# First layer of a four-layer graph network: normalization and residual addition on GpSimd, scaling on ScalarE

## What was changed

ScalarE no longer normalizes x in the first layer: GpSimd does, with four `tensor_scalar` on 128x128, and the relu is taken by ScalarE when it keeps the transposed tile. VectorE no longer multiplies and adds into x: ScalarE writes the scaled product into a tile `at_s` (in the place of x + b0), and GpSimd adds that to x. The bias b0 + 0.5 is a product of TensorE, `ones2` by `b0_rows` (its high and its low part in two rows), ahead of the projection, in the same PSUM bank; VectorE makes `b0_rows` in the preparation. VectorE multiplies the denominator straight out of PSUM. GpSimd's power of the degrees goes from the first layer to the second step of the recurrence. The waits follow from this: the aggregation of a group now waits for the scaled copy of the one before (`a_at`).

```diff
@@ -91,7 +91,8 @@
         c0 = sb("c0", [P, 2])
-        b0row = sb("b0row", [P, P])
+        b0row = sb("b0row", [P, P + 2])
+        b0_rows = sb("b0_rows", [P, P + 2], F32R)
         ab = sb("ab", [P, 1])
...
@@ -364,19 +365,30 @@
 
-            def x_plus_b(g, b, _):
-
-                pool.wait_ge(w_small, 16 * len(W_SMALL))
-                pool.wait_ge(x_ld[b], (g - b) * 8 + 16)
-                back(pool, a_x1, g - 1)
-                pool.tensor_tensor(xb_s[:, b], x_all[:, g], bcast(b0row[:, :]), ALU.add).then_inc(a_xb, 1)
+            def normalize_x(g, b, _):
+
+                pool.wait_ge(ln_nmr, g + 1)
+                back(pool, a_T, g - 1)
+                for j in range(GW):
+                    last = pool.tensor_scalar(h_s[:, b, j], x_all[:, g, j], rstd[:, b, j:j + 1], nmr[:, b, j:j + 1],
+                                              ALU.mult, ALU.add)
+                last.then_inc(ln_h, 1)
+
+            def add_attended(g, b, _):
+
+                pool.wait_ge(a_at, g + 1)
+                pool.tensor_tensor(x_all[:, g], x_all[:, g], at_s[:, b], ALU.add).then_inc(a_x1, 1)
 
             def deg_pow(g, b, _):
 
                 pool.wait_ge(a_s3, g * 2 + 1)
                 pool.tensor_tensor(deg[:, g], deg[:, g], half[:, :], ALU.pow).then_inc(d_pow, 1)
 
-            sweep((1, [(-1, x_plus_b), (4, ln_pow(A_PH)), (-3, deg_pow)]), (1, [(4, ln_pow(B_PH))]))
+            sweep((1, [(4, ln_pow(A_PH)), (3, normalize_x), (-3, add_attended)]), (1, [(4, ln_pow(B_PH))]))
+
+            def deg_pow_in_second_step(g, b, l):
+                if l == 1:
+                    deg_pow(g, b, l)
 
...
@@ -402,7 +414,7 @@
 
-            sweep((STEPS, [(0, h_minus_n)]), (1, [(-4, add_b2), (2, ln_pow(D_PH)), (-7, once(pow_e)), (-15, once(lambda g: pow_e(1)))]))
+            sweep((STEPS, [(0, h_minus_n), (0, deg_pow_in_second_step)]), (1, [(-4, add_b2), (2, ln_pow(D_PH)), (-7, once(pow_e)), (-15, once(lambda g: pow_e(1)))]))
             pool.wait_ge(d_HT, NG)
...
@@ -482,6 +494,18 @@
                     return
+                dve.wait_ge(w_small, 16 * len(W_SMALL))
+                dve.tensor_scalar(b0row[:, 0:P], b0row[:, 0:P], 0.5, None, ALU.add)
+                dve.memset(b0row[:, P:P + 2], 0.0).then_inc(p_b0, 1)
+                dve.wait_ge(p_b0, 1)
+                dve.tensor_copy(b0_rows[:, :], b0row[:, :]).then_inc(p_b0, 1)
+                dve.wait_ge(p_b0, 2)
+                dve.tensor_tensor(b0row[:, :], b0row[:, :], b0_rows[:, :].bitcast(F32), ALU.subtract).then_inc(p_b0, 1)
+                dve.wait_ge(p_b0, 3)
+                dve.tensor_scalar(b0_rows[:, :], b0_rows[:, :].bitcast(F32), ident[:, 0:1], None, ALU.mult).then_inc(p_b0, 1)
+                dve.wait_ge(p_b0, 4)
+                dve.scalar_tensor_tensor(b0_rows[:, :], b0row[:, :], ident[:, 1:2], b0_rows[:, :].bitcast(F32),
+                                         ALU.mult, ALU.add).then_inc(p_b0, 1)
                 for k in range(TB):
...
@@ -530,7 +554,6 @@
                     dve.tensor_tensor(ckq[rows], ps[rows, 5, col:col + 1], bias[rows], ALU.add)
-                dve.tensor_scalar(b0row[:, :], b0row[:, :], 0.5, None, ALU.add)
                 last = dve.tensor_tensor(ce[:, :], ps[:, 5, 128:256], ce[:, :], ALU.add)
...
@@ -561,21 +584,14 @@
                 den = small[:, b, 2].rearrange("p (k j) -> p k j", j=2)
-                dve.tensor_copy(den, agg[:, :, :, P])
+                back(dve, a_at, g - 1)
+                dve.tensor_tensor(den, agg[:, :, :, P], ef[:, g].rearrange("p (k j) -> p k j", j=2), ALU.mult).then_inc(a_s1, 1)
                 dve.tensor_scalar(deg[:, g].rearrange("p (k j) -> p k j", j=2), agg[:, :, :, P + 1], 1.0, None,
                                   ALU.add).then_inc(a_s3, 1)
-                dve.wait_ge(a_s3, 2 * g + 1)
-                dve.tensor_tensor(small[:, b, 2], small[:, b, 2], ef[:, g], ALU.mult).then_inc(a_s1, 1)
                 dve.wait_ge(a_s1, g + 1)
                 dve.reciprocal(small[:, b, 3], small[:, b, 2]).then_inc(a_s2, 1)
                 dve.wait_ge(a_s2, g + 1)
                 dve.tensor_tensor(small[:, b, 4], small[:, b, 3], ef[:, g], ALU.mult).then_inc(a_s3, 1)
-                dve.wait_ge(a_s3, 2 * g + 2)
-                dve.wait_ge(a_xb, g + 1)
-                for j in range(GW):
-                    last = dve.scalar_tensor_tensor(x_all[:, g, j], ps[:, 4 + j // 2, (j % 2) * 256:(j % 2) * 256 + P],
-                                                    small[:, b, 4, j:j + 1], xb_s[:, b, j], ALU.mult, ALU.add)
-                last.then_inc(a_x1, 1)
 
...
@@ -810,8 +826,17 @@
                     back(act, a_proj, g - 1)
-                dst = flat(hT_s[:, b]) if layer == 0 else hT_all[:, g]
-                act.activation(dst, ps[:, 0], ACT.Copy).then_inc(a_hT, 1)
+                dst, step = (flat(hT_s[:, b]), ACT.Relu) if layer == 0 else (hT_all[:, g], ACT.Copy)
+                act.activation(dst, ps[:, 0], step).then_inc(a_hT, 1)
+
+            def scale_attended(g, b, _):
+
+                act.wait_ge(a_s3, 2 * g + 2)
+                back(act, a_x1, g - 1)
+                for j in range(GW):
+                    last = act.activation(at_s[:, b, j], ps[:, 4 + j // 2, (j % 2) * 256:(j % 2) * 256 + P], ACT.Copy,
+                                          scale=small[:, b, 4, j:j + 1])
+                last.then_inc(a_at, 1)
 
...
@@ -840,7 +865,7 @@
 
-            sweep((1, [(2, prepare), (0, keep_adjT), (1, lambda g, b, _: keep_T(g, b, 0)), (0, exps), (3, ln_apply(A_PH, h_s, free_h))]),
+            sweep((1, [(2, prepare), (0, keep_adjT), (1, lambda g, b, _: keep_T(g, b, 0)), (-2, scale_attended), (0, exps)]),
                   (1, [(1, lambda g, b, _: keep_T(g, b, 1)), (3, aggregated), (3, ln_apply(B_PH, h_s, free_h))]))
...
@@ -1069,16 +1094,20 @@
                 back(pe, a_Y, g - 1)
-                for j in range(GW):
-                    o = (j % 2) * 256
-                    last = pe.matmul(ps[:, 2 + 4 * b + j // 2, o:o + P + 2], hT_s[:, b, j], W0e[:, :], start=True, stop=True)
+                if isinstance(g, int) and g == 0:
+                    pe.wait_ge(p_b0, 5)
+                for k in range(2):
+                    bank = ps[:, 2 + 4 * b + k].rearrange("p (j e) -> p j e", e=256)[:, :, 0:P + 2]
+                    pe.matmul(bank, ones2[:, :], bcast(b0_rows[:, :], 2), start=True, stop=False)
+                    for j in range(2):
+                        last = pe.matmul(bank[:, j], hT_s[:, b, 2 * k + j], W0e[:, :], start=False, stop=j == 1)
                 last.then_inc(a_proj, 1)
 
             def aggregate(g, b, _):
 
                 pe.wait_ge(a_Y, g + 1)
                 pe.wait_ge(a_adjT, g + 1)
-                back(pe, a_x1, g)
+                back(pe, a_at, g)
                 for j in range(GW):
```

More of the change, by code:

```diff
@@ L160, in build @@
         p_ahi = sem("prep_act_high")
-        p_ce = sem("prep_output_bias")
+        p_ce, p_b0 = sem("prep_output_bias"), sem("prep_first_bias")
         dve_met, pool_met, sp_met = sem("vector_waits_met"), sem("gpsimd_waits_met"), sem("sync_waits_met")
@@ L172, in build @@
         a_proj, a_exp, a_Y, a_agg = sem("a_projected"), sem("a_exps"), sem("a_Y"), sem("a_aggregated")
-        a_edges, a_xb, a_s1, a_s2, a_s3 = sem("a_edges"), sem("a_xb"), sem("a_den"), sem("a_rden"), sem("a_scale")
+        a_edges, a_at, a_s1, a_s2, a_s3 = sem("a_edges"), sem("a_attended"), sem("a_den"), sem("a_rden"), sem("a_scale")
         a_x1 = sem("a_x1")
@@ L221, in build @@
         W_SMALL = [(r_qb, qb_in.partition_broadcast(P)), (r_kb, kb_in.partition_broadcast(P)),
-                   (ab[:, :], ab_in.partition_broadcast(P)), (b0row[:, :], b0_in.partition_broadcast(P)),
+                   (ab[:, :], ab_in.partition_broadcast(P)), (b0row[:, 0:P], b0_in.partition_broadcast(P)),
                    (b2row[:, :], b2_in.partition_broadcast(P)), (ce[:, :], fpb_in.partition_broadcast(P))]
@@ L227, in build @@
         out_dram = out.rearrange("(g j) n d -> n g j d", j=GW)
-        adj_s, h_s, hT_s, adjT_s, xb_s = work[0], work[1], work[2], work[3], work[4]
+        adj_s, h_s, hT_s, adjT_s, at_s = work[0], work[1], work[2], work[3], work[4]
         gate_r, gate_z, pre_n, cand_n, diff, _, new_h = work
```

## What the kernel has to compute

```python
h = jnp.maximum(_layernorm(x, axis=-1), 0.0)
# first layer, hidden = h, mask = adj
h = jnp.einsum('bnd,ed->bne', hidden, W_w) + W_b
e = h @ a_w[:Dh];  f = h @ a_w[Dh:]
u = mask * jnp.exp(e[:, :, None] + f[:, None, :] + a_b[0])
a = u / jnp.sum(u, axis=2, keepdims=True)
x = x + jnp.einsum('bnm,bmd->bnd', a, h)
# second layer: 5 steps of a gated recurrence over A = (adj != 0)
# third layer: relu((D^-1/2 (adj + I) D^-1/2 h) W2^T + b2)
# fourth layer: attention with 8 heads and a sigmoid; each is added to x
```

## Where the time went without the edit

| what | value |
|---|---|
| median of three runs | 956.06 us |
| profiled execution, its own time | 955.69 us |
| span of its trace | 953.9 us |
| busy over the span: TensorE, VectorE, ScalarE, GpSimd | 92%, 79%, 82%, 69% |
| busy from 48 to 72 us: TensorE, VectorE, ScalarE, GpSimd | 17.54, 21.92, 23.80, 19.55 of 24.00 us |
| granted TensorE clock from 48 to 72 us | 1.00 |
| GpSimd: x + b0, 128x512 (L372), mean of 16 | 1,271 ns |
| GpSimd: power -1/2 of 128x4 for the normalizations (L364), mean of 48 | 1,036 ns |
| GpSimd: power -1/2 of the degrees, 128x4 (L377), mean of 16 | 1,046 ns |
| VectorE: scaled addition to x, 128x128 (L576), 40 to 95 us, mean of 52 | 345 ns |
| TensorE: projection, 128x130 (L1074), 40 to 95 us, mean of 112 | 275 ns |

### One profiled run, no edit

One profiled execution on the slowest core, in us unless ns is written; L12 is line 12 of the kernel. 1 busy time (PEld: TensorE's weight loads), 2 busy tenths in 40 slices (PEclk: granted clock), 3 DMA queues, 4 the chain that ended last, 5 costly groups with the idle time before them and its releaser, 6 DMA issues.

```text
span 953.9 us, 18631 instructions
## 1 busy us (share of the span) xinstructions
PE 876.8 (92%) x5433; PEld 760.7 (80%) x5433; DVE 754.1 (79%) x2717; ACT 779.1 (82%) x1581; POOL 654.2 (69%) x560
## 2 busy tenths in 40 slices
PE   4677689999999999999999977779999999999997
PEld 3666568888888888888888866658888888888886
DVE  4798967666666666666669999988999999999885
ACT  3799787777777777777776647989999999999996
POOL 3387525555555655656556756679999999999896
PEclk9999999999999999999999989999999999999999
DMA  7241000000000000000000012110100111011100
GB/s 211 67 128 39 2 1 1 1 1 1 1 1 1 1 1 1 1 1 2 1 1 1 22 35 73 53 36 16 49 26 26 28 33 43 27 27 28 32 22 23
DMA packets 48138, 25.36 MB, mean 27 GB/s; under 512 B 2851, under 2 KB 47606, under 8 KB 48038
## 3 DMA queue, kind: packets, MB, share of 16 engines
q1 hardware_dynamic: 46768, 23.44, 8.6%
q10 hardware_dynamic: 1078, 0.53, 0.2%
q0 software_dynamic: 192, 0.20, 0.1%
HBM read 18.92 MB, written 4.19 MB: 24 GB/s over the span
## 4 chain that ended last, share of the span: by engine, by line
PE 46%; POOL 26%; DVE 10%; issue 10%; ACT 7%; DMA 1%; SPq 1%; DVEq 0%; POOLq 0%; ACTq 0%
POOL edges L418 13%; PE ps L1105 11%; PE ps L1107 11%; PE ps L1106 11%; PE ps L1158 6%; POOL gT_all L411 6%; POOL edges L411 6%; PE ps L1137 4%; ACT work L787 3%; DVE bn L448 2%; ACT work L833 1%; DVE mv L454 1%; DMA hT_all<-in_L_gnn_fc_w 1%; DVE gT_all L583 1%; ACT hT_all L914 1%
## 5 line engine op out<-in xcount | busy, mean ns | idle before, releaser
L386 POOL TENSOR_TENSOR work<-hT_all,work 128x512 f32<-128x512 f32 x80 | 120.9, 1511 | 174.2 <-ACT work L879 174.2
L1105 PE MATMUL ps<-split,gru_w 128*128 128x512 f32 x480 | 195.2, 407 | 1.4 <-DVE split L596 1.4
L1107 PE MATMUL ps<-split,gru_w 128*128 128x512 f32 x480 | 188.1, 392 | 0.0
L1106 PE MATMUL ps<-split,gru_w 128*128 128x512 f32 x480 | 187.2, 390 | 0.0
L418 POOL TENSOR_TENSOR edges<-edges,small 128x512 f32<-128x512 f32 x128 | 140.0, 1094 | 0.0
L1250 PE MATMUL ps<-hT_all,edges 128*128 128x128 f32 x1024 | 135.8, 276 | 0.0
L390 POOL TENSOR_TENSOR work<-work 128x512 f32<-128x512 f32 x80 | 129.4, 1618 | 6.3
L1250 PEld LDWEIGHTS ps<-hT_all,edges 128*128 128x128 f32 x1024 | 125.6, 192 | 1.0
L619 DVE SCALAR_TENSOR_TENSOR work<-ps,gate_b,work 128x512 f32<-128x512 f32 x80 | 60.1, 751 | 72.1 <-ACT work L871 72.0
L596 DVE TENSOR_TENSOR split<-hT_all,split 128x512 fp32r<-128x512 f32 x80 | 72.5, 907 | 51.2 <-ACT split L854 51.2
L1107 PEld LDWEIGHTS ps<-split,gru_w 128*128 128x128 f32 x480 | 90.1, 188 | 20.6
(11 more groups left out here) (171 smaller groups left out, 2275.1 us busy)
## 6 DMA issues: line engine op xcount, KB each, us to landing
gT_all<-in_adj SPq DMA_DIRECT2D x32, 256.0 KB, 2.9
x_all<-in_x SPq DMA_DIRECT2D x16, 256.0 KB, 3.3
work<-in_adj SPq DMA_DIRECT2D x16, 256.0 KB, 2.7
out_x<-x_all SPq DMA_DIRECT2D x16, 256.0 KB, 2.3
gru_w<-split SPq DMA_DIRECT2D x64, 4.0 KB
gru_w<-gru_w SPq DMA_DIRECT2D x64, 4.0 KB
hT_all<-in_L_gnn_fp_w ACTq DMA_DIRECT2D x1, 512.0 KB, 8.6
hT_all<-in_L_gnn_fc_w SPq DMA_DIRECT2D x1, 512.0 KB, 8.9
```

The costliest lines, as they stand in the source:

```text
L386: pool.tensor_tensor(flat(diff[:, b]), hT_all[:, g], flat(cand_n[:, b]), ALU.subtract).then_inc(c_d, 1)
L1105: pe.matmul(ps[:, bank], hi, split[:, b, src], start=start, stop=False)
L1106: pe.matmul(ps[:, bank], lo, split[:, b, src], start=False, stop=False)
L1107: return pe.matmul(ps[:, bank], hi, split[:, b, src + 1], start=False, stop=stop)
```

## A guess before measuring

ScalarE was taken to bound the first layer's steady groups at 3.99 us, VectorE the last at 4.15 us; a 3.55 us period saves 0.4 us in some twelve groups: 956.1 - 4.8 = 951.3 us, range 947.5 to 955.5.

## Measured

The kernel needs nearly the same time, 0.44% less.

The changed kernel takes 953.36 us, the median of eleven runs (951.18 to 956.61). The kernel before, run beside it, takes 957.91 us (eleven runs, 955.24 to 959.70). The ratio is 0.9956 with a 95% interval of 0.9943 to 0.9969, so the change wins 4.2 us, 0.44% (3.0 to 5.5 us by the interval); the two medians differ by 4.6 us. The forecast was 951.3 us, a gain of 4.8 us.

The account below looks back on a forecast made before the run.

Parts of the forecast that it names:

- the same amount in each of twelve groups: First layer's steady groups: new period 3.55 us, so some twelve groups save 0.4 us each, 4.8 us.
- ScalarE falls from 3.99 to about 3.5 us a group: First layer, ScalarE: loses four normalizations (1.65 us a group), gains four scaled copies out of PSUM (1.14 us).
- GpSimd needs 3.3 to 3.6 us a group: First layer, GpSimd: power about 1.04 us, addition 1.27 to 1.62 us, four normalizations 0.8 to 1.0 us.
- The case in which I saw the kernel slower: GpSimd pays about 0.45 us per 128x128 normalization: group 4.46 us, kernel about 962 us; slower had chance 0.07.
- The ends of the layer save nothing: Last three groups: ScalarE's second-layer normalizations beside the scaling, about 5 us a group, give back what VectorE saves; saving nothing.
- The powers of the degrees cost nothing in the recurrence: Degrees' powers moved to the recurrence, where TensorE is the bound and GpSimd idles: nothing.
- TensorE rises to 3.3 us a group and stays under the bound: First layer, TensorE: 2.9 us a group plus two products of 260 columns, 0.2 us each by estimate: 3.3 us.
- Preparing b0 on VectorE costs nothing: Preparation: VectorE makes b0 while it waits for weights: nothing.

## Review

### Why the total was right and its parts were not

**Main cause of the outcome.** The change swaps one full engine for another. Before, ScalarE's work made a group of 3.99 us. After, GpSimd's does: one power (1.02 us), four normalizations (1.75 us) and one addition (1.27 us), laid end to end with no idle time, give 3.97 us (the records add up to 4.04 us, as they overlap a little). In the steady groups nothing is won. The 4.2 us come from the ends of the layer: about 1.6 us at the start (0.62 to the first aggregation, 0.98 in groups 0 to 4), 0.56 us in groups 8 to 12 and 2.23 us behind the last group, while ScalarE's double work in groups 12 to 15 gives 0.60 us back. That is 3.8 us; the other 0.4 us are small differences elsewhere, most of them (0.3 us) behind the first layer. An experiment stands behind the 2.23 us; the other shares are read from one trace of each kernel. Three runs show that GpSimd's work is the period. With the degrees' powers put back beside it, a group took 5.00 us and the kernel 963.98 us. With one normalization of four given to VectorE, a group took 3.71 us and the kernel 948.64 us. With TensorE's b0 products left out, a group stayed at 3.97 us and the time at 954.45 us.

**The total was near by luck.** I forecast a gain of 4.8 us, the same amount in each of twelve groups and nothing at the ends. A steady group gave almost nothing (0.06 us in four of them), and the ends gave nearly all of the 4.2 us: two misses of opposite sign.

**ScalarE falls from 3.99 to about 3.5 us a group: right.** In the changed kernel the second aggregation follows the first by 3.41 us and the third by 3.49 us (45.68 to 49.17 us), while GpSimd has no addition yet and needs 3.13 us a group. From 48 to 72 us ScalarE is busy 21.47 of 24 us, 3.55 us a group.

**GpSimd needs 3.3 to 3.6 us a group: the step that failed.** I took a 128x512 with immediate scalars, 0.64 us, and made 0.8 to 1.0 us of it for four 128x128 with two scalars per partition. One such instruction took 0.44 us, nearly what ScalarE paid (1.65 us for four), and four took 1.75 us. The addition came out at 1.27 us, the low end of the 1.27 to 1.62 us I allowed. The period was 3.97, not 3.55 us, and the 4.8 us of twelve groups weren't there. The sum was also written too narrow: with the power at 1.04 us my own terms add up to 3.11 to 3.66 us, not 3.3 to 3.6. The case in which I saw the kernel slower had the right price for the normalizations (1.8 us), and reached 4.46 us a group only because it also took 1.62 us for the addition. The true case lay between: one price from each.

**The ends of the layer save nothing: wrong, and it hid the other miss.** For the start I had no term. Until the additions begin, GpSimd's group is 3.13 us and ScalarE's 3.5 us, so the first groups run faster than the steady ones. GpSimd is also relieved again once the first layer's normalizations run out. For the last three groups I said that ScalarE needs about 5 us each (they took 5.01, 5.08 and 3.97 us, 14.06 us in all, against 13.46 before) and that VectorE's relief is used up by it. It wasn't. With its statistics done in time, VectorE has 0.5 us of small operations left after the last aggregation, in place of finishing other work, the small operations and 1.13 us of products: 1.66 instead of 3.89 us. With the addition put back on VectorE, this stretch was 3.98 us again.

**The powers of the degrees cost nothing in the recurrence: the traces agree.** In the second step of the recurrence, which is the second layer, TensorE is busy all the time in both kernels (230 to 330 us, busy time of TensorE, its weight loads, VectorE, ScalarE and GpSimd, then the granted clock). Before:

```profile
230.00:330.00 100.00, 100.00 (x549) 86.17 (x548) 65.68 (x92) 75.19 (x129) 57.09 (x37) 1.00 0.00 1
```

After, with sixteen more operations on GpSimd:

```profile
230.00:330.00 100.00, 100.00 (x553) 86.32 (x552) 66.24 (x93) 74.90 (x129) 71.39 (x53) 1.00 0.00 1
```

**TensorE rises to 3.3 us a group and stays under the bound: right.** It is busy 19.41 of 24 us, 3.2 us a group. I gave a b0 product 0.2 us without naming a row. One spans 0.37 us in the trace, but the next product starts 0.20 to 0.21 us after it. With these products left out TensorE was still busy 19.04 of 24 us, so they cost it less than I put.

**Preparing b0 on VectorE costs nothing: the trace agrees.** Its six operations run from 12.96 to 14.50 us, after VectorE has waited 6 us for the small weights, and the ten products of the preparation start no later than before (18.91 against 19.13 us).

**Which part carries the gain.** It is the normalization's move, given that GpSimd is relieved of other work. With it and without the moved addition the kernel takes 949.33 us, with the moved addition and the normalization back on ScalarE 967.77 us, with both 953.36 us. The moved addition costs 4.0 us net: it fills GpSimd, and it loads ScalarE in groups 12 to 15. Moving the powers of the degrees off GpSimd is needed too: with them put back the kernel took 963.98 us, more than the 957.65 us of the kernel before beside it.

**Not settled.** Ten unchanged products of the preparation took 3.46 us in some profiled executions and 5.2 to 5.5 us in others, in kernels with the same preparation. Their cause wasn't tried. The 0.77 us gained from the start of the recurrence on and the 0.46 us lost just ahead of it have no experiment of their own either, nor have the gains at the start of the layer.

### What to carry to other kernels

Work that leaves the busiest engine is worth only what the receiving engine leaves of the group, so add up the receiver from rows of the same operation, the same kind of scalars and the same shape. Here one 128x512 at 0.64 us said little of four 128x128, which took 1.75 us. Where the new sum isn't known to 10%, give the case in which both engines come out equal a term of its own, and look at the first and the last groups separately: there each engine has other work, and a change that is neutral in the middle can win or lose at the ends. And try the parts of a combined change singly, as one of them may be paying for another.

### What the runs showed of the hardware

GpSimd's `tensor_scalar` on 128x128 with two scalars per partition took 0.44 us (mean of 24: 447 ns), while one on 128x512 with immediate scalars took 0.64 us. A quarter of the columns took two thirds of the time. Whether that is a fixed part of each instruction or the price of the scalars per partition, no run here separates. ScalarE took the same four normalizations in 1.65 us, GpSimd in 1.75 us.

A product of 128x4 on VectorE, 0.16 us elsewhere, took 1.04 us in the steady groups: it started at 58.81 us and ended at 59.85 us, with GpSimd's addition, which ran from 58.56 to 59.84 us. Over the whole kernel:

```profile
L594 DVE TENSOR_TENSOR small<-small,gT_all x16: 161/1017/1173, 43.8 to 104.1; 128x4 f32<-128x4 f32 x16
```

The reciprocal just ahead of it, with one input, took its usual 0.18 us beside the same addition. The Trainium skill's page "SBUF — State Buffer", section "Who interferes with whom", says that a VectorE instruction with two SBUF inputs contends with a GpSimd instruction that reads SBUF, that the ports they share are an exclusive lock, and that the order of issue decides which of them waits. By that rule, the trace agrees: the product, issued second, ended with the addition. Here the stall seems to cost nothing: it delays ScalarE's copy by 0.35 us a group, which ScalarE can spare while GpSimd is the bound. No run took the stall away alone. In the run with one normalization on VectorE, the operation held was another, the variance plus epsilon (L475, 1.07 us from 66.54 to 67.61 us, beside an addition from 66.32 to 67.59 us), and there it stands ahead of GpSimd's next power, which started at 67.69 us. That operation has one input from SBUF, so the rule for two inputs doesn't explain it, and no run here shows why it was held.
